# Routed mixture: plain fp32 products, all gathers before all scatters, rows turned two experts ahead, loads within the first stage

## The chip, the cores and the metric

The kernel runs on one core of one Trainium2 chip. The metric is device time in microseconds, the median over runs. The core has a matrix engine (PE, with weight loads listed as PEld), a vector engine (DVE), a scalar engine (ACT), GpSimd (POOL) and SyncE (SP), which only issues transfers here. The engines run their own instruction lists in order and wait for each other by semaphores.

## What is computed

A chain of six layers over x of 2048 tokens by 128: routed mixture, linear attention of second order, routed mixture, dense mixture, attention, dense mixture. The change is in the routed mixture, which runs twice (first and third stage). Cut to what matters:

```python
probs = softmax(x @ Wr);  w_topk, e_topk = top_k(probs, 2)
pos = rank of each choice within its expert;  keep = pos < 512
buf[e, pos] = x                                  # 8 experts x 512 rows x 128
h = rms(buf, norm_w)
gate = gelu(h @ Wg);  up = h @ Wu                # 128 -> 256 each
buf_out = (gate * up) @ Wd + buf
combined = x + sum over the two choices of w * buf_out[e, pos]
fout = gelu(rms(x) @ fWg) * (rms(x) @ fWu) @ fWd + x
out = where(a choice was dropped, fout, combined)
```

## The kernel before

A routed mixture (`routed_block`) is one block in which each engine has a hand-written list. It works in three parts.

In the opening x is normalised (`layer_norm`: DVE makes statistics and rows xr, PE transposes them, ACT copies them out as xT), the router's logits are multiplied on PE (`logits`, L708), and DVE works out softmax, the two best experts, each row's place in its expert and the index tables `to_row` and `from_row` (`route_logits` to `route_index`). The rows xr are stored to DRAM (`kept_rows`) by SP. Beside this runs an overflow network over all tokens ("first": `first_up`, `first_step`, `first_hidden`, `first_down`), in four chunks of 512 tokens.

In the middle come the eight experts. For expert e GpSimd fetches its 512 rows with four indirect transfers (`gather`, L300) into one of GB = 4 tiles `xg`. PE turns them (`turn_rows`, L672), ACT makes the high part `xghi` (`high_rows`, L376) and DVE the low part `xglo` (`low_rows`, L542). Each product is made of three passes in the rounded type fp32r: high by high, high by low, low by high (`up`, L685 to L687, 512 columns; `down`, L700 to L702, 128 columns). The weights too are split into high and low parts: by ACT (`split`, `split_down`) and by DVE (`rest_up`, `rest_down`), for the first two sets by GpSimd (`rest_of_weights`). ACT takes the Gelu (`step`, L383), DVE multiplies (`hidden`, L566), both split the result again (L387, L572). `down` leaves the output in PSUM, ACT copies it to one of two tiles `ys` (`rows_out`, L393), and GpSimd sends its 512 rows to `slot_rows` with four indirect transfers (`scatter`, L308). `rows_out` of expert e waits until the scatter of expert e - 2, which used the same tile, has landed. GpSimd's list sets the order: gathers of experts 1 to 4, then a scatter of e and a gather of e + 4 in turn, at the end four scatters.

```python
            for e in range(1, GB + 1):
                gather(e)
            ...
            for e in range(1, SEQ):
                scatter(e)
                if e + GB < SEQ:
                    gather(e + GB)
```

PE's list for the experts is `turn_rows(e + 1)`, `up(e + 1)`, `down(e)`; ACT's is `high_rows`, `split`, `step` of the next expert, then `split_down` and `rows_out` of this one.

In the tail SP waits for all scatters and loads `slot_rows` back (L282), ACT weighs the rows (`weigh_rows`) and DVE adds them to x (`combine`).

Ahead of the first stage stands a block of its own (L2141 to L2151) in which SP issues 19 loads: four pieces of x, the identity and the small constants. All engines meet before and after each block.

Of the kernel before, what the change touches and what calls it, by code (L numbers as in the profile page):

```python
# [24 lines left out]
P = 128  # L25
# [128 lines left out]
def routed_block(nc, g, tag, weights, kept_rows, slot_rows):  # L154
# [5 lines left out]
    GB = 4  # L160
    FAR = 2.0 * NE * CAP
    clear = not g["cleared"]
    g["cleared"] = True
    with ExitStack() as c:
# [6 lines left out]
        pool_norm, act_norm, dve_norm, pe_norm, rms, s_xT, s_xlo, s_xr = layer_norm(nc, g, sb, sem, "A")  # L171
# [30 lines left out]
        hhi = [sb(f"hhi{i}", [P, F, CAP], F32R) for i in range(2)]  # L202
        hlo = [sb(f"hlo{i}", [P, F, CAP], F32R) for i in range(2)]
# [6 lines left out]
        s_raw = [sem(f"s_raw{i}") for i in range(2)]  # L210
        s_scaled = sem("s_scaled")
        s_uphi = sem("s_uphi")
        s_uplo = sem("s_uplo")
        s_dnhi = sem("s_dnhi")
        s_dnlo = sem("s_dnlo")
# [17 lines left out]
        s_xghi = sem("s_xghi")  # L233
        s_xglo = sem("s_xglo")
# [3 lines left out]
        s_hhi = sem("s_hhi")  # L238
        s_hlo = sem("s_hlo")
# [16 lines left out]
        FIRST_OUT = (0, 1, 0, 2)  # L256

        @block.sync
        def _(sp):
            def load(n):  # L260
                if n >= 2:
                    sp.wait_ge(s_uplo, n - 1)
                    sp.wait_ge(s_dnlo, n - 1)
                sp.dma_start(raw[n % 2][:], weights[n]).then_inc(s_raw[n % 2], 16)

            load(0)
            load(1)
# [9 lines left out]
            for n in range(2, SEQ):  # L277
                load(n)
# [7 lines left out]
        def _(pool):  # L286
            def rest_of_weights(n):
                pool.wait_ge(s_scaled, n + 1)
                pool.wait_ge(s_uphi, n + 1)
                pool.tensor_tensor(uplo[n][:], scaled[:], uphi[n][:].bitcast(F32), ALU.subtract).then_inc(s_uplo, 1)  # L290
                pool.wait_ge(s_dnhi, n + 1)
                pool.tensor_tensor(dnlo[n][:], raw[n][:, UP:UP + F * P], dnhi[n][:].bitcast(F32),
                                   ALU.subtract).then_inc(s_dnlo, 1)

# [20 lines left out]
            if clear:  # L315
# [24 lines left out]
        def _(act):  # L340
            def split(n):
                act.wait_ge(s_raw[n % 2], 16 * (n // 2 + 1))
                norm = raw[n % 2][:, WC - 8:WC - 7]
                if n < 2:
                    if n:
                        act.wait_ge(s_uplo, 1)
                    act.activation(scaled[:], raw[n % 2][:, 0:UP], ACT.Copy, scale=norm).then_inc(s_scaled, 1)
                else:
                    act.wait_ge(s_ring, 2 * NC if n == 2 else 2 * NC + 4 * (n - 2))
                act.activation(uphi[n % 2][:], raw[n % 2][:, 0:UP], ACT.Copy, scale=norm).then_inc(s_uphi, 1)  # L350

            def split_down(n):
                if n >= 2:
                    act.wait_ge(s_down, NC if n == 2 else NC + n - 2)
# [1937 lines left out]
```

## Time and profile before

| what | value |
|---|---|
| median of 3 runs | 1421.05 us (1418.32 to 1434.24) |
| the profiled execution, its own time | 1430.32 us |
| its span, first to last instruction | 1428.5 us |
| granted PE clock, mean share of full speed | 0.89 |
| busy: PE, DVE, ACT, GpSimd | 1206.2, 929.0, 756.2, 401.9 us |
| first routed mixture with the loading block | 0 to 161.9 us |
| second routed mixture | 505.2 to 654.9 us |

All rows are of one profiled execution. Times in a row are microseconds from the span's start unless ns stands there. A shape "128x512" is partitions by elements. In a timeline, "[3.83 <-issue]" is the time for which the engine was idle before the instruction and what ended it. PEclk is the share of the full clock (2.4 GHz) granted to PE, on average over the stretch; 0.50 is 1.2 GHz throughout.

### The profile page before, as it was taken

How to read it: one execution, taken by the hardware profiler on the slowest of the kernel's cores; microseconds unless marked ns; L12 is line 12 of the kernel's file. 1: busy time of each engine (PE TensorE's matmuls, PEld its weight loads, DVE VectorE, ACT ScalarE, POOL GpSimd, SP SyncE). 2: the span in 40 equal slices, each digit the busy share in tenths (PEclk: the TensorE clock that was granted, in tenths of full speed). 3: DMA queues.
4: the chain of work that ended last, by engine and by line, in shares of the span. 5: the costliest groups of instructions: out<-in, count | busy, mean ns of one | idle time of the engine just before them, and what ended most of it. 6: DMA issues, size and time to landing. Idle time of an engine off the chain costs nothing. (4 is left out here: it accounts for less than half of the span.)

```text
span 1428.5 us, 20964 instructions
## 1 busy us (share of the span) xinstructions
PE 1206.2 (84%) x7330; PEld 924.9 (65%) x7330; DVE 929.0 (65%) x1580; ACT 756.2 (53%) x1335; POOL 401.9 (28%) x370
## 2 busy tenths in 40 slices
PE   4676299999999967743999999569999878999998
PEld 3565178787878855642877777445666546767776
DVE  5654667574857675537678877734554546789786
ACT  3243543444434334425888888313333336888885
POOL 1566200000000026652146535300000002186445
PEclk9688599999999967875999999757898997999999
DMA  5121300000000022221000000100000000000001
GB/s 168 42 82 54 123 1 2 0 0 0 0 0 0 0 75 59 77 70 55 15 15 19 27 15 15 60 0 1 1 1 2 1 31 1 26 20 15 30 15 30
DMA packets 19815, 41.01 MB, mean 29 GB/s; under 512 B 4515, under 2 KB 9415, under 8 KB 19617
## 3 DMA queue, kind: packets, MB, share of 16 engines
q1 hardware_dynamic: 15648, 31.94, 6.9%
q0 software_dynamic: 4096, 8.16, 2.0%
q8 instruction: 40, 0.66, 0.2%
q14 instruction: 31, 0.25, 0.1%
HBM read 30.89 MB, written 9.44 MB: 28 GB/s over the span
## 5 line engine op out<-in xcount | busy, mean ns | idle before, releaser
L858 DVE TENSOR_TENSOR m_hlo<-m_hid,m_hhi 128x512 fp32r<-128x512 f32 x288 | 304.5, 1091 | 88.2 <-ACT m_hhi L1144 86.3
L1143 ACT ACTIVATE m_hid<-PS,m_raw 128x512 f32<-128x512 f32 x288 | 202.7, 704 | 45.5 <-PE PS L1004 44.1
L1144 ACT ACTIVATE m_hhi<-PS,m_raw 128x512 fp32r<-128x512 f32 x288 | 204.1, 709 | 0.0
L64 POOL MEMSET m_eps_ln<- 128x1 f32 x4 | 0.4, 98 | 605.7 <-POOLq L1381 326.6
L1014 PE MATMUL PS<-m_hhi,m_dnhi 128*128 128x512 f32 x288 | 119.1, 413 | 3.0 <-DVE m_hlo L858 2.8
L1002 PE MATMUL PS<-xhi,m_uphi 128*128 128x512 f32 x288 | 119.1, 413 | 0.6 <-ACT m_hhi L1144 0.6
L140 PE MATMUL PS<-ident,xr 128*128 128x128 f32 x96 | 29.1, 453 | 105.8 <-DVE xr L128 105.8
L1003 PE MATMUL PS<-xlo,m_uphi 128*128 128x512 f32 x288 | 115.2, 400 | 0.0
L1004 PE MATMUL PS<-xhi,m_uplo 128*128 128x512 f32 x288 | 115.0, 399 | 0.0
L955 POOL TENSOR_TENSOR m_acc<-m_acc,m_part 128x512 f32<-128x512 f32 x56 | 77.3, 1380 | 132.0 <-DVE m_part L1302 131.2
L1016 PE MATMUL PS<-m_hlo,m_dnhi 128*128 128x512 f32 x288 | 114.3, 397 | 0.0
L1015 PE MATMUL PS<-m_hhi,m_dnlo 128*128 128x512 f32 x288 | 114.2, 397 | 0.0
L1766 ACT ACTIVATE a_PT<-PS 128x768 f32<-128x768 f32 x64 | 51.9, 811 | 105.3 <-PE PS L1993 105.2
L1466 ACT ACTIVATE h_Ahi<-h_Am 128x512 fp32r<-128x512 f32 x64 | 40.4, 631 | 119.9 <-DVE h_Am L1504 119.9
L1819 DVE TENSOR_REDUCE a_nmax<-PS 128x6 f32<-128x768 f32 x64 | 61.3, 959 | 62.0 <-PE PS L1964 62.0
L1504 DVE TENSOR_TENSOR h_Am<-PS,tri 128x384 f32<-128x384 f32 x128 | 65.3, 552 | 50.8 <-PE PS L1595 50.8
L140 PEld LDWEIGHTS PS<-ident,xr 128*128 128x128 f32 x96 | 17.9, 194 | 115.5 <-DVE xr L128 93.8
L1504 DVE TENSOR_TENSOR h_Wm<-PS,tri 128x384 f32<-128x384 f32 x128 | 68.9, 555 | 17.4 <-PE PS L1608 17.4
L308 POOL DMA_INDIRECT slot_rows<-m_ys,m_to_row x64 | 66.4, 1038 | 39.2 <-ACT m_ys L393 21.5
L300 POOL DMA_INDIRECT m_xg<-kept_rows,m_from_row x64 | 66.1, 1034 | 39.5 <-DVE m_from_row L513 20.6
L1014 PEld LDWEIGHTS PS<-m_hhi,m_dnhi 128*128 128x128 f32 x288 | 55.2, 192 | 27.3 <-DVE m_hlo L858 9.8
L1002 PEld LDWEIGHTS PS<-xhi,m_uphi 128*128 128x128 f32 x288 | 55.3, 192 | 21.3 <-issue 7.2
(346 smaller groups left out, 3096.5 us busy)
## 6 DMA issues: line engine op xcount, KB each, us to landing
m_raw<-in_mixB SPq DMA_DIRECT2D x18, 516.0 KB, 3.3
m_raw<-in_mixA SPq DMA_DIRECT2D x18, 388.0 KB, 3.2
m_Y<-slot_rows SPq DMA_DIRECT2D x8, 512.0 KB, 5.1
kept_rows<-xr SPq DMA_DIRECT2D x8, 256.0 KB, 2.4
slot_rows<-m_zero SPq DMA_DIRECT2D x4, 512.0 KB, 4.2
x<-in_x SPq DMA_DIRECT2D x4, 256.0 KB, 4.4
m_xg<-kept_rows,m_from_row POOLq DMA_INDIRECT x64, 2.7
slot_rows<-m_ys,m_to_row POOLq DMA_INDIRECT x64, 2.3
```

The costliest lines, as they stand in the source:

```text
L308: pool.indirect_dma_start(slot_rows, bass.IndirectOffsetOnAxis(ap=to_row[:, col:col + 1], axis=0), ys[e % 2][:, j * P:(j + 1) * P], None, ...
L858: engine.tensor_tensor(hlo[k % 2][:, m, :], hid[k % 2][:, m, :], hhi[k % 2][:, m, :].bitcast(F32), ALU.subtract).then_inc(s_lo, 1)
L955: pool.tensor_tensor(acc[:, cols], acc[:, cols], part[k % 2][:], ALU.add).then_inc(s_acc, 1)
L1002: pe.matmul(bank, uphi[i][:, w], g["xhi"][:, group(k)], start=True, stop=False)
L1003: pe.matmul(bank, uphi[i][:, w], g["xlo"][:, group(k)], start=False, stop=False)
L1004: pe.matmul(bank, uplo[i][:, w], g["xhi"][:, group(k)], start=False, stop=True).then_inc(s_ring, 1)
L1014: pe.matmul(bank, dnhi[i][:, w], hhi[k % 2][:, f, :], start=f == 0, stop=False)
L1015: pe.matmul(bank, dnlo[i][:, w], hhi[k % 2][:, f, :], start=False, stop=False)
L1016: ins = pe.matmul(bank, dnhi[i][:, w], hlo[k % 2][:, f, :], start=False, stop=f == nf - 1)
L1143: act.activation(hid[k % 2][:, m, :], src, ACT.Gelu_apprx_tanh, bias=bias)
L1144: act.activation(hhi[k % 2][:, m, :], src, ACT.Gelu_apprx_tanh, bias=bias).then_inc(s_gelu, 1)
L1504: dve.tensor_tensor(dst[u % len(dst)][:, h, :], PS[:, bank + h, 0:BLK], g["tri"][:], ALU.mult).then_inc(done, 1)
```

## The change

Products in the routed mixture are made in plain fp32, one instruction each, straight from the loaded weights (`raw`, three tiles instead of two) and from unsplit rows. All high and low parts, and the instructions that make them, go. The scale of the expert's norm, which was multiplied into the weights, is applied when ACT copies the turned rows (`rows_in`, tile `xe`); only the overflow network still has scaled weights (`first_w`). GB is 8, so that `gather` of all experts precedes every `scatter`. PE's list becomes `up(e + 1)`, `turn_rows(e + 2)`, `down(e)`, and ACT's `gelu(e + 1)`, `rows_in(e + 2)`, `rows_out(e)`. A weight load waits only for the `down` that last read its tile. The loading block goes; its loads are issued by SP at the head of the first routed mixture, x and the router's weights first, then three sets of expert weights, then the small constants.

```diff
-    GB = 4
+    GB = 8
+    RB = 3
     FAR = 2.0 * NE * CAP
+    FIRST_OUT = (0, 1, 0, 2)
...
-        pool_norm, act_norm, dve_norm, pe_norm, rms, s_xT, s_xlo, s_xr = layer_norm(nc, g, sb, sem, "A")
+        pool_norm, act_norm, dve_norm, pe_norm, rms, s_xT, _, s_xr = layer_norm(nc, g, sb, sem, "A", split=False)
...
-        raw = [sb(f"raw{i}", [P, WC]) for i in range(2)]
-        scaled = sb("scaled", [P, UP])
-        uphi = [sb(f"uphi{i}", [P, UP], F32R) for i in range(2)]
-        uplo = [sb(f"uplo{i}", [P, UP], F32R) for i in range(2)]
-        dnhi = [sb(f"dnhi{i}", [P, F * P], F32R) for i in range(2)]
-        dnlo = [sb(f"dnlo{i}", [P, F * P], F32R) for i in range(2)]
+        raw = [sb(f"raw{i}", [P, WC]) for i in range(RB)]
+        first_w = sb("first_w", [P, 2 * P])
         xg = [sb(f"xg{i}", [P, ST, P]) for i in range(GB)]
-        xghi = [sb(f"xghi{i}", [P, CAP], F32R) for i in range(2)]
-        xglo = [sb(f"xglo{i}", [P, CAP], F32R) for i in range(2)]
+        xe = [sb(f"xe{i}", [P, CAP]) for i in range(2)]
...
-                if n >= 2:
-                    sp.wait_ge(s_uplo, n - 1)
-                    sp.wait_ge(s_dnlo, n - 1)
-                sp.dma_start(raw[n % 2][:], weights[n]).then_inc(s_raw[n % 2], 16)
-
-            load(0)
-            load(1)
+                if n >= RB:
+                    sp.wait_ge(s_down, NC + n - RB)
+                sp.dma_start(raw[n % RB][:], weights[n]).then_inc(s_raw[n % RB], 16)
+
+            if clear:
+                g["load_x"](sp)
+            for n in range(RB):
+                load(n)
+            if clear:
+                g["load_small"](sp)
...
-            rest_of_weights(0)
-            pool.wait_ge(s_hhi, 1)
-            pool.tensor_tensor(hlo[0][:, 0, :], hid[0][:, 0, :], hhi[0][:, 0, :].bitcast(F32),
-                               ALU.subtract).then_inc(s_hlo, 1)
-            pool.wait_ge(s_sel, 1)
-            rest_of_weights(1)
...
+            def first_weights():
+                act.wait_ge(s_raw[0], 16)
+                norm = raw[0][:, WC - 8:WC - 7]
+                for i in range(2):
+                    act.activation(first_w[:, i * P:(i + 1) * P], raw[0][:, 2 * i * P:(2 * i + 1) * P], ACT.Copy,
+                                   scale=norm).then_inc(s_first_w, 1)
...
-            def high_rows(e):
+            def rows_in(e):
                 act.wait_ge(s_xt, e)
+                act.wait_ge(s_raw[e % RB], landed(e))
                 if e > 2:
                     act.wait_ge(s_ring, 2 * NC + 4 * (e - 2))
-                act.activation(xghi[e % 2][:], PS[:, e % 2, :], ACT.Copy).then_inc(s_xghi, 1)
-
-            def step(e):
+                act.activation(xe[e % 2][:], PS[:, e % 2, :], ACT.Copy,
+                               scale=raw[e % RB][:, WC - 8:WC - 7]).then_inc(s_xe, 1)
+
+            def gelu(e):
...
-            high_rows(1)
-            split(2)
-            step(1)
+            rows_in(1)
+            gelu(1)
             first_out(NC - 1)
-            high_rows(2)
-            split_down(2)
+            rows_in(2)
             rows_out(1)
-            split(3)
-            step(2)
-            split_down(3)
+            gelu(2)
+            rows_in(3)
             for e in range(2, SEQ):
                 if e + 1 < SEQ:
-                    high_rows(e + 1)
-                    if e + 2 < SEQ:
-                        split(e + 2)
-                    step(e + 1)
+                    gelu(e + 1)
                 if e + 2 < SEQ:
-                    split_down(e + 2)
+                    rows_in(e + 2)
                 rows_out(e)
...
-            def low_rows(e):
-                dve.wait_ge(s_xghi, e)
-                dve.tensor_tensor(xglo[e % 2][:], PS[:, e % 2, :], xghi[e % 2][:].bitcast(F32),
-                                  ALU.subtract).then_inc(s_xglo, 1)
...
-                    pe.matmul(bank, uphi[0][:, w], g["xhi"][:, cols], start=True, stop=False)
-                    pe.matmul(bank, uphi[0][:, w], g["xlo"][:, cols], start=False, stop=False)
-                    pe.matmul(bank, uplo[0][:, w], g["xhi"][:, cols], start=False, stop=True).then_inc(s_ring, 1)
...
-                pe.wait_ge(s_uplo, e + 1)
-                pe.wait_ge(s_xglo, e)
+                pe.wait_ge(s_xe, e)
+                pe.wait_ge(s_raw[e % RB], landed(e))
                 for m in range(4):
                     if m % 2 == 0:
                         pe.wait_ge(s_gelu, feats(e - 1) + m // 2 + 1 if e > 1 else NC - 1 + m // 2)
                     else:
                         pe.wait_ge(s_gu, feats(e - 1) + m // 2 + 1 if e > 1 else NC - 1 + m // 2)
                     f = m // 2 + 2 * (m % 2)
-                    w, bank = slice(f * P, (f + 1) * P), PS[:, 4 + m, :]
-                    pe.matmul(bank, uphi[e % 2][:, w], xghi[e % 2][:], start=True, stop=False)
-                    pe.matmul(bank, uphi[e % 2][:, w], xglo[e % 2][:], start=False, stop=False)
-                    pe.matmul(bank, uplo[e % 2][:, w], xghi[e % 2][:], start=False, stop=True).then_inc(s_ring, 1)
+                    pe.matmul(PS[:, 4 + m, :], raw[e % RB][:, f * P:(f + 1) * P], xe[e % 2][:],
+                              start=True, stop=True).then_inc(s_ring, 1)
...
-                        pe.matmul(out, hhi[e % 2][:, f, cols], dnhi[e % 2][:, w], start=f == 0, stop=False)
-                        pe.matmul(out, hhi[e % 2][:, f, cols], dnlo[e % 2][:, w], start=False, stop=False)
-                        ins = pe.matmul(out, hlo[e % 2][:, f, cols], dnhi[e % 2][:, w], start=False, stop=f == F - 1)
+                        ins = pe.matmul(out, hid[e % 2][:, f, j * P:(j + 1) * P],
+                                        raw[e % RB][:, UP + f * P:UP + (f + 1) * P], start=f == 0, stop=f == F - 1)
...
-            pe.wait_ge(s_idx, 4)
             down(1)
             up(2)
+            turn_rows(3)
             for e in range(2, SEQ):
                 if e + 1 < SEQ:
-                    turn_rows(e + 1)
                     up(e + 1)
+                if e + 2 < SEQ:
+                    turn_rows(e + 2)
                 down(e)
...
+        def load_x(sp):
+            given = a["x"].rearrange(tokens, p=P)
+            for k in range(NC):
+                sp.dma_start(g["x"][:, 4 * k:4 * k + 4, :], given[:, 4 * k:4 * k + 4, :]).then_inc(g["s_x"][k], 16)
+                if k == 1:
+                    sp.dma_start(g["ident"][:], a["ident"]).then_inc(g["s_ident"], 16)
+            sp.dma_start(g["routerA"][:], a["routerA"]).then_inc(g["s_router"], 16)
+
+        def load_small(sp):
+            for name in small:
+                if name not in ("ident", "routerA"):
+                    sp.dma_start(g[name][:], a[name]).then_inc(s_in, 16)
```

GpSimd's list at the experts of the first mixture (m1_xg: gathered rows, m1_ys: output rows), before and then now:

```order
L300 DMA m1_xg3<-kept_rows,m1_from_row 128x128 x4
L300 DMA m1_xg0<-kept_rows,m1_from_row 128x128 x4
L308 DMA slot_rows<-m1_ys1,m1_to_row 4096x128 x4
L300 DMA m1_xg1<-kept_rows,m1_from_row 128x128 x4
L308 DMA slot_rows<-m1_ys0,m1_to_row 4096x128 x4
L300 DMA m1_xg2<-kept_rows,m1_from_row 128x128 x4
L308 DMA slot_rows<-m1_ys1,m1_to_row 4096x128 x4
L300 DMA m1_xg3<-kept_rows,m1_from_row 128x128 x4
```

```order
L284 DMA m1_xg6<-kept_rows,m1_from_row 128x128 x4
L284 DMA m1_xg7<-kept_rows,m1_from_row 128x128 x4
L284 DMA m1_xg0<-kept_rows,m1_from_row 128x128 x4
L292 DMA slot_rows<-m1_ys1,m1_to_row 4096x128 x4
L292 DMA slot_rows<-m1_ys0,m1_to_row 4096x128 x4
L292 DMA slot_rows<-m1_ys1,m1_to_row 4096x128 x4
L292 DMA slot_rows<-m1_ys0,m1_to_row 4096x128 x4
L292 DMA slot_rows<-m1_ys1,m1_to_row 4096x128 x4
```

The eight groups of scatters, which stood between gathers from expert 5 on, now follow the last gather.

PE's list around expert 2 before (L701 and L702 end `down`, L672 turns rows, L685 to L687 are the passes of `up`), and around experts 3 to 5 now (L598 `down`, L584 `up`, L572 `turn_rows`):

```order
L701 MATMUL PS<-m1_dnlo0,m1_hhi0 128x128
L702 MATMUL PS<-m1_dnhi0,m1_hlo0 128x128
L672 MATMUL PS<-ident,m1_xg2 128x128 x4
L685 MATMUL PS<-m1_xghi0,m1_uphi0 128x512
L686 MATMUL PS<-m1_xglo0,m1_uphi0 128x512
L687 MATMUL PS<-m1_xghi0,m1_uplo0 128x512
```

```order
L598 MATMUL PS<-m1_raw2,m1_hid0 128x128 x8
L584 MATMUL PS<-m1_xe0,m1_raw1 128x512 x4
L572 MATMUL PS<-ident,m1_xg5 128x128 x4
L598 MATMUL PS<-m1_raw0,m1_hid1 128x128 x8
L584 MATMUL PS<-m1_xe1,m1_raw2 128x512 x4
L572 MATMUL PS<-ident,m1_xg6 128x128 x4
L598 MATMUL PS<-m1_raw1,m1_hid0 128x128 x8
```

The product of an expert stood right behind the turn of its rows; now the eight products of an older expert's `down` stand between.

GpSimd's list up to its first subtraction, before in the opening of the first mixture, and now in the second stage (names with h_):

```order
L320 CAST placeb<-place 128x128
L320 CAST lanesb<-lanes 128x32
L320 CAST markb<-mark 128x32
L290 ISA
L290 TENSOR_TENSOR m_uplo<-m_scaled,m_uphi 128x512
L292 TENSOR_TENSOR m_dnlo<-m_raw,m_dnhi 128x256
L323 TENSOR_TENSOR m_hlo<-m_hid,m_hhi 128x512
```

```order
L166 UNCONDITIONAL_BRANCH
L1329 UNCONDITIONAL_BRANCH
L64 MEMSET h_eps_ln 128x1
L65 MEMSET h_eps_rms 128x1
L1335 ISA
L1335 TENSOR_TENSOR h_wloq<-h_wq,h_whiq 128x256
L1335 TENSOR_TENSOR h_wlok<-h_wk,h_whik 128x256
```

The row ISA stands ahead of the first TENSOR_TENSOR of the program, and has moved with it to the second stage.

## Rows read from the trace of the kernel before

**Rows 1.** Stretches: us, busy of PE, PEld, DVE, ACT, POOL, PEclk, DMA, GB/s.

```profile
0.00:13.66 13.66, 0.00 (x0) 0.00 (x0) 3.19 (x16) 1.49 (x2) 3.44 (x13) 1.00 0.63 169
...
49.86:145.54 95.68, 68.26 (x364) 58.99 (x363) 45.99 (x96) 37.84 (x69) 66.50 (x64) 0.80 0.22 64
145.54:161.90 16.36, 0.00 (x0) 0.00 (x0) 8.73 (x24) 9.45 (x32) 0.01 (x1) 0.50 0.38 132
...
542.00:637.00 95.00, 66.77 (x365) 57.52 (x363) 46.23 (x96) 37.84 (x69) 66.08 (x64) 0.82 0.22 64
637.00:654.90 17.90, 0.00 (x0) 0.00 (x0) 8.72 (x24) 9.45 (x32) 0.00 (x1) 0.50 0.34 120
```

**Rows 2.** Timeline of GpSimd (POOL): start, duration, engine, line, operation, idle before.

```profile
49.86 1.23 POOL L300 DMA_INDIRECT m_xg<-kept_rows,m_from_row  x1 [10.36 <-DVE m_from_row L513]
...
69.91 0.99 POOL L300 DMA_INDIRECT m_xg<-kept_rows,m_from_row  x1 [0.30 <-issue]
...
135.43 1.10 POOL L308 DMA_INDIRECT slot_rows<-m_ys,m_to_row  x1 [4.60 <-ACT m_ys L393]
...
144.56 0.98 POOL L308 DMA_INDIRECT slot_rows<-m_ys,m_to_row  x1 [0.31 <-issue]
...
542.00 1.06 POOL L300 DMA_INDIRECT m_xg<-kept_rows,m_from_row  x1 [10.26 <-DVE m_from_row L513]
...
636.02 0.98 POOL L308 DMA_INDIRECT slot_rows<-m_ys,m_to_row  x1 [0.30 <-issue]
```

**Rows 3.** Waits between 49.8 and 145.6 us: total, times, longest.

```profile
POOL slot_rows L308 <- ACT m_ys L393: 10.6, 3, 4.6
```

**Rows 4.** Timeline of PE in the first routed mixture.

```profile
74.62 0.60 PE L672 MATMUL PS<-ident,m_xg 128*128 128x128 f32 x4
79.05 0.47 PE L685 MATMUL PS<-m_xghi,m_uphi 128*128 128x512 f32 x1 [3.83 <-issue]
...
110.12 0.39 PE L685 MATMUL PS<-m_xghi,m_uphi 128*128 128x512 f32 x1
110.35 0.39 PE L686 MATMUL PS<-m_xglo,m_uphi 128*128 128x512 f32 x1
```

**Rows 5.** Timeline of the DMA issues on SP, end of the first routed mixture.

```profile
146.86 1.75 SPq L282 DMA_DIRECT2D m_Y<-slot_rows  x4
```

**Rows 6.** Groups of ACT's instructions by form, 49.8 to 145.6 us.

```profile
L393 ACT ACTIVATE m_ys<-PS 128x512 f32<-128x512 f32 x8 | 4.7, 586 | 6.5 <-PE PS L702 6.5
```

**Rows 7.** Timeline of PE in two later stages, plain fp32 products.

```profile
300.02 0.39 PE L1607 MATMUL PS<-h_Am 128*128 128x128 f32 x2
300.24 0.39 PE L1608 MATMUL PS<-h_Am 128*128 128x128 f32 x2
...
923.40 1.06 PE L1916 MATMUL PS<-xT,a_w 128*128 128x256 f32 x2
924.26 1.06 PE L1917 MATMUL PS<-xT,a_wrot 128*128 128x256 f32 x2
```

**Rows 8.** Timeline of the opening: SP, DVE and PE.

```profile
1.78 1.52 SPq L2146 DMA_DIRECT2D x<-in_x  x3
...
10.47 3.00 DVE L99 BATCH_NORM_STATS2 st<-x 128x6 f32<-128x128 f32 x15 [10.47 <-PEq L2141]
...
13.38 0.28 DVE L100 BATCH_NORM_STATS2 st<-x 128x6 f32<-128x128 f32 x1
...
24.75 3.42 PE L708 MATMUL PS<-routerA,xT 128*128 128x8 f32 x16
...
34.85 0.23 PE L727 MATMUL PS<-m_sel,strictb 128*128 128x128 bf16 x1 [1.58 <-DVE m_sel L476]
```

**Rows 9.** The line that loads x (L2146): issue to landing.

```profile
DMA to landing us min/median/max: 2.9/4.4/4.8
```

**Rows 10.** Timeline of GpSimd: first subtractions of two stages.

```profile
27.44 1.26 POOL L290 TENSOR_TENSOR m_uplo<-m_scaled,m_uphi 128x512 fp32r<-128x512 f32 x1 [12.56 <-ACT m_uphi L350]
...
169.73 0.72 POOL L1436 TENSOR_TENSOR h_wloq<-h_wq,h_whiq 128x256 fp32r<-128x256 f32 x1 [7.70 <-DVE xr L128]
```

More of the change, by code:

```diff
@@ L208, in routed_block @@
         zero = sb("zero", [P, 2 * ST * P]) if clear else None
[L210 to L215, printed above, removed]
+        s_raw = [sem(f"s_raw{i}") for i in range(RB)]
+        s_first_w = sem("s_first_w")
         s_rows = sem("s_rows")
@@ L254, in uses, with landed @@
             return (e + 1) // 2
-        FIRST_OUT = (0, 1, 0, 2)
+        def landed(n):
+            return 16 * (n // RB + 1)
         @block.sync
@@ L276, in _ @@
                     sp.dma_start(by_lane[:, k * 2 * ST * P:(k + 1) * 2 * ST * P], zero[:]).then_inc(s_zero, 16)
-            for n in range(2, SEQ):
+            for n in range(RB, SEQ):
                 load(n)
@@ L567, in hidden @@
                                       ALU.mult).then_inc(s_gu, 1)
-            def rests(e):
-                for m in range(F):
-                    dve.wait_ge(s_hhi, feats(e) + m + 1)
-                    dve.tensor_tensor(hlo[e % 2][:, m, :], hid[e % 2][:, m, :], hhi[e % 2][:, m, :].bitcast(F32),
-                                      ALU.subtract).then_inc(s_hlo, 1)
             def residual(e):
@@ L607, in _ @@
             route_index()
-            first_rest(1)
             first_hidden(2)
-            first_rest(2)
             first_hidden(3)
-            low_rows(1)
-            first_rest(3)
-            rest_up(2)
+            route_weights()
             hidden(1)
-            rests(1)
-            low_rows(2)
-            route_weights()
-            rest_down(2)
-            for e in range(1, SEQ):
+            hidden(2)
+            residual(1)
+            for e in range(2, SEQ):
                 if e + 1 < SEQ:
-                    if e > 1:
-                        low_rows(e + 1)
-                    if e + 2 < SEQ:
-                        rest_up(e + 2)
                     hidden(e + 1)
-                    rests(e + 1)
-                if e + 2 < SEQ:
-                    rest_down(e + 2)
                 residual(e)
@@ L658, in first_down @@
                 for t in range(4):
[L659 to L662 removed]
+                    ins = pe.matmul(PS[:, FIRST_OUT[k], t * P:(t + 1) * P], hid[k % 2][:, 0, t * P:(t + 1) * P],
+                                    raw[0][:, UP:UP + P], start=True, stop=True)
                 ins.then_inc(s_down, 1)
@@ L2129, in macaron @@
         g["s_ident"] = ctx.enter_context(nc.semaphore("s_ident"))
+        g["s_router"] = ctx.enter_context(nc.semaphore("s_router"))
         g["s_in"] = s_in
-        g["all_in"] = 16 * (len(small) - 1)
+        g["all_in"] = 16 * (len(small) - 2)
         tokens = "(t p) d -> p t d"
@@ L2139, in macaron @@
         g["sem"] = sem
-        with nc.Block() as block:
-            @block.sync
-            def _(sp):
-                given = a["x"].rearrange(tokens, p=P)
-                for k in range(NC):
-                    sp.dma_start(g["x"][:, 4 * k:4 * k + 4, :], given[:, 4 * k:4 * k + 4, :]).then_inc(g["s_x"][k], 16)
-                    if k == 0:
-                        sp.dma_start(g["ident"][:], a["ident"]).then_inc(g["s_ident"], 16)
-                for name in small:
-                    if name != "ident":
-                        sp.dma_start(g[name][:], a[name]).then_inc(s_in, 16)
+        def load_x(sp):
[9 more added lines that the diff above has]
+                    sp.dma_start(g[name][:], a[name]).then_inc(s_in, 16)
+        g["load_x"], g["load_small"] = load_x, load_small
         def mixture(kind, tag, out=None):
```

108 lines of the change are left out of this document (23 added, 85 removed).

## The prediction

> **What bounds the kernel now.** I read the busy times by stretch first [rows 1]. The change touches the two routed mixtures. Each has an opening that ends when the routing table is known (at 49.86 us in the first mixture, at 542.0 in the second), a middle of 95.68 and 95.0 us, and a tail of 16.4 and 17.9 us. No engine looks full in the middle by its share: of 95.68 us PE is busy for 68.26, GpSimd (POOL) for 66.50, DVE and ACT for less than half. So the share does not tell, and I read GpSimd's instructions one after another [rows 2]. The reader is to see that the middle begins with a gather at 49.86 and ends with a scatter, at 144.56 + 0.98. Between lie 64 indirect transfers, each of them issued by GpSimd. The 16 gathers at the front start 20.05 us apart from first to last, 1.337 us each; the last eight scatters start 9.13 us apart, 1.304 us each. At these rates 64 transfers take 32 x 1.337 + 31 x 1.304 + 0.98 = 84.2 us, so their issue alone fills 84 of the 95.68 us. The waits [rows 3] give most of the rest: 10.6 us in three waits for output rows (m_ys) that ACT had not copied yet. Those are late because of PE [rows 4]: it turns an expert's gathered rows at 74.62 and starts that expert's product at 79.05 only, 3.83 us idle, since the turned rows must first pass ACT and DVE (high and low part) and PE has nothing queued in between. The opening of the first mixture is a chain on DVE and PE behind the loading of x; the tail waits for the last scatter [rows 5] and then only loads and adds.
>
> **The change part by part.** Durations are those of the profiled execution, 1430.32 us (span 1428.5); the median of the runs is 1421.05, 9.3 us less, and I carry the differences over unscaled.
>
> *Gathers ahead of scatters.* The count of transfers stays 64 for each mixture, so GpSimd's 84.2 us stay. What can go are its waits. After the change 32 gathers run without a wait, since each expert has a tile of its own: 32 x 1.337 = 42.8 us. Then come scatters, four to an expert, 4 x 1.304 = 5.2 us an expert, provided that each expert's output rows are there in time. That proviso is the heart of the sum. Only two output tiles exist, so ACT's copy for expert 3 waits until expert 1 has been scattered. ACT works in order: behind that copy are queued the Gelus of expert 5, the row copy of expert 6 and so on, and PE waits for those.
>
> So let S be the start of the first scatter. By then PE is done with experts 1 to 4. A transfer lands 2.3 us after it starts (144.56 to the issue on SP at 146.86, [rows 2, 5]). ACT copies expert 3 out from S + 3.9 + 2.3 = 6.2; then come two Gelus and one row copy, at some 0.6 us each [rows 6], and PE starts expert 6 at about S + 8.7.
>
> What PE needs for an expert I take from plain fp32 rows of other stages [rows 7]. A plain product shows as two records. Pairs of 256 columns start 0.86 us apart at the low clock, so a record is 0.43; a one-pass product of 512 columns takes 0.23 us at the high clock (110.12 to 110.35, [rows 4]), and I take a plain record of 256 columns as the same. A plain product of 512 columns then takes 4 x 0.23 = 0.92 us at 2.4 GHz and 4 x 0.43 = 1.7 us at 1.2 GHz. Of 128 columns the two records take 0.22 us (300.02 to 300.24), and 0.43 at the low clock (16 records in 3.42 us, [rows 8]). An expert has 4 wide products, 4 turns (0.6 us by the row at 74.62, 1.2 at half the clock) and 8 narrow products: 3.7 + 0.6 + 1.8 = 6.1 us warm, 6.8 + 1.2 + 3.4 = 11.4 us cold. Before, 12 wide passes of 0.23 and 24 narrow ones of 0.11 made 2.8 and 2.6: the wide products become dearer by a third, the narrow ones cheaper by a third.
>
> With PE's first burst taken cold and the rest warm, PE multiplies expert 6 from S + 8.7 to 15.5, then turns a tile and finishes expert 5 at 17.9; its copy ends at 18.5. Each further expert adds 6.1 us, the last ones less, as nothing is left to turn: the copies of experts 5 to 8 end at S + 18.5, 24.6, 30.1 and 32.9 (the last when its tile is free), and the scatters want them at 20.9, 26.1, 31.3 and 36.5. All are in time, by 1.2 us or more. So GpSimd bounds the whole middle: 84.2 us in place of 95.68 and 95.0, **-11.5 and -10.8 us**. Bounds: 83 us each if the longer transfers among the 16 are gone (-2.4 together), and no gain if PE stays cold (below).
>
> *Work taken out.* The splits on ACT, DVE and GpSimd lie beside GpSimd's transfers; nothing in the new sum waits for them, so by themselves they are worth nothing. Turning rows two experts ahead puts narrow products between a turn and the product that needs it; that removes PE's 3.83 us, and its worth is in the sum already.
>
> *The opening.* DVE's statistics start at 10.47, when the whole loading stage has been issued, and end at 13.66 [rows 8]. x's last issue starts near 2.8 us (the third of the row at 1.78), and the longest landing is 4.8 [rows 9]: 7.6. With four tiles at 0.2 (15 between 10.47 and 13.38) and 0.1 to start, the statistics end at 8.5: **-5.2 us**. Three weight loads of 0.4 MB now follow x in the queue. If they shared its bandwidth evenly, 2.2 MB at the 169 GB/s of [rows 1] would land at 13 us and the gain would be 0; at best x lands after 4.4, -5.6. I take -5.2, since x stands ahead in the queue. The small constants come last: 2.8 MB at 169 GB/s is 17 us, and GpSimd's seven casts end near 19; DVE wants them after the exponentials, not before 28.17 - 5.2 = 23.0, so they are covered. PE's logits end at 28.17 (24.75 + 3.42); the two first products, 8 plain records at 0.86, end 6.8 us later when cold, 35.0, against the start of the rank product at 34.85. Against that goes PE's wait for a second copy of the rows. I take 0, bounds -0.2 to +0.4 a mixture.
>
> *A moved set-up.* The order shows a set-up row (ISA) of GpSimd, ahead of its first subtraction, moved from the opening, where 12.56 us of waiting covered it, into the next stage, where 7.7 us do [rows 10]. I take 0; at worst 12.56 - 7.7 = +4.9.
>
> **Sum:** -11.5 - 10.8 - 5.2 = -27.5, so 1402.8 for the profiled execution and **1393.6** on the median.
>
> **The rivals.**
>
> *PE stays at 1.2 GHz in the scatter half.* For it: the granted clock was only 0.80 in the first middle and 0.50 in the tail where PE idles [rows 1], and PE now idles for longer before it resumes. Against it: from S + 8.7 on it has work without a gap. An expert then takes 11.4 us: the copy of expert 5 ends at S + 20.7 (in time), of 6 at 32.1 (6.0 late), of 7 at 42.3, and the scatters end at S + 52.4 instead of 41.4. The middles are 95.2 us: gains of 0.5 and -0.2, with the opening -5.5, so 1416.
> The Trainium skill, "TensorE: Matmul & The Clock Gate", section "HAM oscillation — how this bites in real kernels", says that bursts of products between waits for transfers are slowed down again at each wait; by that rule the loop that waits for scatters would stay slow, which is this rival. The trace agrees that a stretch without products stands at the low level (0.50 in the tail).
>
> *PE becomes the bound (slower).* If plain records did not overlap, each would cost its whole duration: 1.06 us for a pair of 256 columns less the step of 0.43 leaves 0.63 for one, so 1.26 for 512 columns; 0.39 less 0.11 leaves 0.28 for 128 columns, 0.56 at half the clock. An expert takes 8 x 1.26 + 1.2 + 16 x 0.56 = 20.3 us, the scatters end at S + 83, and each middle is 126 us: +30.3 and +31.0, less 5.2, so 1477. It decides from about 11.4 us of PE time an expert, where the gain is gone. Against it: the pairs overlap at both clocks [rows 7].
>
> *The opening is not shortened*, because x lands no earlier among the weights: -22.3, so 1399.
>
> **How the numbers follow.** Forecast 0.75; cold PE 0.14; PE the bound 0.03; opening not shortened 0.08. The forecast's own range is 1388 (clean transfers, and a median as low against this sum as the lowest run, 2.7 us) to 1404 (set-up uncovered, some late copies). The range reaches into the cold case, which may hold for a part of the experts: 1386 to 1412. One per cent, about what a measurement of this kernel can tell from no change, ends at 1406.8: faster 0.84 (the forecast, the third rival and the milder part of the first, less some for what I do not see), same 0.12, slower 0.04.
>
> **What would show it.** Right: 64 indirect transfers in about 84 us in both mixtures, gathers 1.3 us apart, scatters that wait for no output tile, PE idle before expert 6, DVE's statistics over by 8.5 us. Wrong: gaps over 1 us between groups of four scatters, with the granted clock near 0.5 beside them (first rival) or near 1 (second); statistics past 10 us; GpSimd's first subtraction of the next stage later than 7.8 us after that stage starts. If transfers issued 32 in a row stood further apart than 1.34 us, the whole sum would be off.

## The result, and the profile after

The changed kernel takes 1382.3 us (median; 1378.83 to 1399.58), the kernel before on the same chip 1423.77: a ratio of 0.9692, 95% interval 0.9616 to 0.9768. The ratio is not that of these two medians, because it leaves out the one slow run of 1399.58 us. Five more rounds gave 0.9707 (0.9662 to 0.9752). The forecast was 1393.6 with a range from 1386: the direction holds, the time is below the range.

The profiled execution took 1378.83 us, its span 1377.0. Its stretches, in the columns of [rows 1]:

```profile
41.59:124.77 83.18, 55.19 (x254) 35.20 (x253) 21.77 (x56) 22.20 (x37) 63.97 (x64) 0.85 0.26 78
...
483.11:517.11 34.00, 22.01 (x116) 16.25 (x117) 23.68 (x67) 8.45 (x15) 3.88 (x11) 0.63 0.19 66
517.11:599.91 82.80, 55.99 (x255) 35.16 (x253) 21.65 (x56) 22.16 (x37) 63.59 (x64) 0.85 0.26 78
```

The middles went from 95.68 and 95.0 us to 83.18 and 82.8. DVE's last statistics in the first opening, beside [rows 8]:

```profile
8.02 0.27 DVE L100 BATCH_NORM_STATS2 st<-x 128x6 f32<-128x128 f32 x1
```

GpSimd's timeline answers to [rows 2] and [rows 10]:

```profile
41.59 1.23 POOL L284 DMA_INDIRECT m_xg<-kept_rows,m_from_row  x1 [25.96 <-DVE m_from_row L467]
...
82.29 1.00 POOL L284 DMA_INDIRECT m_xg<-kept_rows,m_from_row  x1 [0.30 <-issue]
83.59 1.02 POOL L292 DMA_INDIRECT slot_rows<-m_ys,m_to_row  x1 [0.30 <-issue]
...
123.79 0.98 POOL L292 DMA_INDIRECT slot_rows<-m_ys,m_to_row  x1 [0.30 <-issue]
...
149.25 0.72 POOL L1335 TENSOR_TENSOR h_wloq<-h_wq,h_whiq 128x256 fp32r<-128x256 f32 x1 [7.68 <-DVE xr L128]
```

The 32 gathers start 1.313 us apart ((82.29 - 41.59) / 31), the 32 scatters 1.297 ((123.79 - 83.59) / 31). GpSimd's waits in this stretch (columns as in [rows 3]) name no output row any more; what is left of them, for gathers and scatters alike, is a step of 0.3 between two issues:

```profile
POOL slot_rows L292 <- issue: 9.8, 32, 0.3
```

PE's timeline answers to [rows 4]:

```profile
92.06 5.55 PE L584 MATMUL PS<-m_xe,m_raw 128*128 128x512 f32 x8 [12.31 <-ACT m_xe L342]
...
99.67 3.60 PE L584 MATMUL PS<-m_xe,m_raw 128*128 128x512 f32 x8
103.11 0.60 PE L572 MATMUL PS<-ident,m_xg 128*128 128x128 f32 x4
103.55 1.95 PE L598 MATMUL PS<-m_raw,m_hid 128*128 128x128 f32 x16
105.33 3.60 PE L584 MATMUL PS<-m_xe,m_raw 128*128 128x512 f32 x8
```

PE idles for 12.31 us and resumes with expert 6 at 92.06, 8.5 us after the first scatter, its first products in part at the low clock (5.55 us for what then takes 3.60). From there an expert takes 105.33 - 99.67 = 5.66 us, and the gap between turn and product of [rows 4] is gone.

The difference of the two profiled executions, 51.5 us, stretch by stretch:

| stretch | before | after | difference | forecast |
|---|---|---|---|---|
| to the end of the statistics | 13.66 | 8.29 | -5.4 | -5.2 |
| from there to the first gather | 36.2 | 33.3 | -2.9 | 0 |
| first middle | 95.68 | 83.18 | -12.5 | -11.5 |
| first tail | 16.4 | 16.7 | +0.3 | 0 |
| second opening | 36.8 | 34.0 | -2.8 | 0 |
| second middle | 95.0 | 82.8 | -12.2 | -10.8 |
| second tail | 17.9 | 17.7 | -0.2 | 0 |
| **both mixtures** | | | **-35.7** | **-27.5** |
| attention | 262.75 | 251.38 | -11.4 | 0 |
| linear attention, two dense mixtures | 854.1 | 849.7 | -4.4 | 0 |

So there are two questions: what the 8.2 us in the mixtures are that the forecast lacks, and whether attention, whose code is untouched, became faster.

### The profile page after: what moved, and what is told of

Same layout as the page of the kernel before. It is cut to its first block and busy times, and to the rows that moved or that the text cites. A ratio compares the mean times of both kernels' runs of the same rounds, so it can differ in the third digit from the quotient of the medians.

```text
span 1377.0 us, 20243 instructions
## 1 busy us (share of the span) xinstructions
PE 1165.1 (85%) x7090; PEld 858.3 (62%) x7090; DVE 869.8 (63%) x1490; ACT 714.5 (52%) x1251; POOL 390.2 (28%) x368
## 5 line engine op out<-in xcount | busy, mean ns | idle before, releaser
L284 POOL DMA_INDIRECT m_xg<-kept_rows,m_from_row x64 | 64.3, 1005 | 75.0 <-DVE m_from_row L467 56.1
L584 PE MATMUL PS<-m_xe,m_raw 128*128 128x512 f32 x128 | 63.2, 640 | 25.9 <-ACT m_xe L342 25.9
L491 DVE TENSOR_TENSOR m_hid<-m_gate,PS 128x512 f32<-128x512 f32 x32 | 21.7, 687 | 87.6 <-ACT m_gate L350 40.7
L913 PEld LDWEIGHTS PS<-m_hhi,m_dnhi 128*128 128x128 f32 x288 | 54.7, 190 | 27.5 <-DVE m_hlo L757 9.3
```

The lines of the kernel that those rows point to most:

```text
L284: pool.indirect_dma_start(xg[e % GB][:, j, :], None, kept_rows, bass.IndirectOffsetOnAxis(ap=from_row[:, col:col + 1], axis=0), bounds_che ...
L913: pe.matmul(bank, dnhi[i][:, w], hhi[k % 2][:, f, :], start=f == 0, stop=False)
```

## The experiments

Theory: (1) the openings became shorter because GpSimd's splits had held up DVE's small operations; (2) the middles' gain comes from the shorter way of an expert without splits as much as from the order; (3) attention's 11.4 us are the clock of one execution. Rivals: the forecast's own steps (work beside the path is worth nothing; the order carries the middle), and a real gain in the later stages. A stretch of the changed kernel repeats within some 0.5 us (its middles took 83.18 and 82.80 us in one profile, 83.13 and 82.85 in another), a whole run only within 1%, so most of these runs are read by stretch. The variants have one profile each, with both mixtures in it.

### Both kernels once more

No edit.

> The changed kernel once more, with five rounds against the kernel before. Theory: the change is worth what its two routed mixtures lost in the first pair of profiles, 20.5 + 15.2 = 35.7 us (to the start of the second stage, and over the third), and the 11.4 us that the attention stage lost there is the granted clock of that one execution of the kernel before (0.83 against 0.87). Then the median difference is 34 to 39 us, a ratio of 0.973 to 0.976, and this profile has the same mixtures within 0.5 us (middles 83.2 and 82.8). Rival: the later stages did become faster; then the difference is 45 to 52 us, a ratio near 0.965.

> The kernel before once more, for its profile beside the one above. Theory: its attention stage, from its first load to the load of the next stage, takes 251 to 254 us in an execution whose clock stays up there, as after the change (251.4), and 262.75 in the first profile is clock; both routed mixtures repeat within 1 us (first stage 161.9, third 149.7). Rival: attention takes 260 us or more again, so that what the change does to it is real.

Measured: 1389.69 us against 1429.14 in the medians. Attention in the changed kernel's second profile, then the first middle and attention in that of before (columns of [rows 1]):

```profile
871.98:1136.23 264.25, 221.24 (x1776) 146.86 (x1776) 124.69 (x242) 84.75 (x128) 4.35 (x7) 0.81 0.03 9
```

```profile
50.27:150.37 100.10, 71.84 (x364) 61.33 (x363) 45.97 (x96) 37.87 (x69) 67.27 (x64) 0.77 0.20 61
...
914.99:1177.93 262.94, 220.30 (x1776) 146.28 (x1776) 124.78 (x242) 84.75 (x128) 4.30 (x7) 0.82 0.03 9
```

Attention takes 264.25 us in the changed kernel too, at a granted clock of 0.81; over all profiles of this study it lies between 251.4 (0.87) and 276.3 (0.76), and the longest belongs to a variant of the changed kernel. Expected of before was 251 to 254, which did not come; but the changed kernel's 264 says the same more strongly: the 11.4 us are clock. The mean over the eleven profiles of the changed kernel and its variants is 262.0 us, over the three of the kernel before and its variant 261.8. The other untouched stages, 4.4 us in the table, take 849.7 to 852.9 us in the eleven and 852.1 to 854.2 in the three; whether some 2 us of that are real stays open. The mixtures of the changed kernel repeat. Those of before do not: its first middle was 100.10 us this time, as GpSimd waited 14.8 us for output rows in place of 10.6, and PE's granted clock there was 0.77 in place of 0.80. So the first and the second mixture of this pair differ by 25.7 + 16.3 = 42.0 us where the first pair had 35.7, and the measured medians differ by 39.5. The ratio lies below the range expected for it: the theory took the kernel before at its luckier execution, as the forecast had.

### GpSimd's work put back beside DVE

Edit to the changed kernel (the second run has memsets in the same places):

```
+            pool.wait_ge(s_lg, 1)
+            pool.tensor_tensor(pad[1][:, 0:2 * P], pad[0][:, 0:2 * P], pad[0][:, 2 * P:4 * P], ALU.subtract)
+            pool.wait_ge(s_cum, 1)
+            pool.memset(pad[1][:, 2 * P:4 * P], 0.0)
+            pool.tensor_tensor(pad[2][:], pad[0][:], pad[0][:], ALU.subtract)
...
             pool.wait_ge(s_rows, 16 * NC)
```

> The changed kernel with GpSimd work put back into both openings: one tensor_tensor of 256 columns when the logits are scaled, and after the rank product two of 512 and one of 256 columns, on tiles that nothing else uses; they read and write SBUF. Theory: GpSimd's operations hold up DVE's small ones on the route chain (two-input operations, casts and scalar operations wait for the end of GpSimd's current one). Then DVE's subtraction of the maximum goes from 0.29 to about 0.68, the product of pick and slot from 0.43 to about 1.3, the cast and the mask from 0.18 to 0.4 to 0.7 each, and the stretch from the end of the statistics to the first gather grows from 33.3 to 35 to 36 us, in the second mixture from 34.0 to 35.7 to 36.5. Rival (the prediction's own step): work beside the chain is worth nothing, 33.3 and 34.0 within 0.2, and the 2.8 us came from the splits of ACT and DVE in the norm. The middles stay at 83 us by both.

> As the run before, but the GpSimd work put back is memsets, which write SBUF and read nothing, at the same places and some 0.6 and 2.5 us long. Theory (the rule of the Trainium skill, SBUF — State Buffer, Who interferes with whom): two-input operations of DVE stay at 0.29 and 0.43, as a memset does not read; the cast and the mask may wait if they run in a mode with two ports, 0.18 to 0.4 to 1.0 each, if the memsets still run then: 33.3 to 33.8 to 34.8 us. Rival: any GpSimd operation holds up any DVE operation, 35 to 36 us as with the reads. Second rival: nothing is held up, 33.3.

First the kernels before and after, in the first opening. DVE before (start, duration, line):

```profile
28.85 0.68 DVE L456 TENSOR_TENSOR m_lg<-m_lg,m_mx 128x128 f32<-128x128 f32 x1
...
36.31 1.37 DVE L484 TENSOR_TENSOR m_at<-m_pick,m_adj 128x256 f32<-128x256 f32 x1
37.72 0.42 DVE L485 TENSOR_REDUCE m_slot<-m_at 128x32 f32<-128x256 f32 x1
38.17 0.68 DVE L486 CAST m_whole<-m_slot 128x32 int32<-128x32 f32 x1
38.89 0.65 DVE L487 TENSOR_SCALAR m_low<-m_whole 128x32 int32<-128x32 int32 x1
```

GpSimd beside it, before:

```profile
28.66 0.73 POOL L292 TENSOR_TENSOR m_dnlo<-m_raw,m_dnhi 128x256 fp32r<-128x256 f32 x1
36.14 1.26 POOL L323 TENSOR_TENSOR m_hlo<-m_hid,m_hhi 128x512 fp32r<-128x512 f32 x1 [6.75 <-ACT m_hhi L365]
37.36 1.46 POOL L290 TENSOR_TENSOR m_uplo<-m_scaled,m_uphi 128x512 fp32r<-128x512 f32 x1
38.78 0.71 POOL L292 TENSOR_TENSOR m_dnlo<-m_raw,m_dnhi 128x256 fp32r<-128x256 f32 x1
```

DVE after, the same operations:

```profile
22.89 0.29 DVE L410 TENSOR_TENSOR m_lg<-m_lg,m_mx 128x128 f32<-128x128 f32 x1
...
29.95 0.43 DVE L438 TENSOR_TENSOR m_at<-m_pick,m_adj 128x256 f32<-128x256 f32 x1
30.41 0.42 DVE L439 TENSOR_REDUCE m_slot<-m_at 128x32 f32<-128x256 f32 x1
30.87 0.18 DVE L440 CAST m_whole<-m_slot 128x32 int32<-128x32 f32 x1
31.08 0.18 DVE L441 TENSOR_SCALAR m_low<-m_whole 128x32 int32<-128x32 int32 x1
```

Four of the five lost 0.39 + 0.94 + 0.50 + 0.47 = 2.3 us, and each of the four had begun while GpSimd was at work and ended 0.03 to 0.28 us after an operation of GpSimd ended (38.17 + 0.68 = 38.85 after 37.36 + 1.46 = 38.82). The reduction, in the same place, had lost nothing. With GpSimd's reads put back, GpSimd and DVE:

```profile
30.13 1.04 POOL L313 TENSOR_TENSOR m_pad<-m_pad 128x512 f32<-128x512 f32 x1
31.13 1.22 POOL L314 TENSOR_TENSOR m_pad<-m_pad 128x512 f32<-128x512 f32 x1
...
30.48 0.97 DVE L449 TENSOR_TENSOR m_at<-m_pick,m_adj 128x256 f32<-128x256 f32 x1
31.48 0.42 DVE L450 TENSOR_REDUCE m_slot<-m_at 128x32 f32<-128x256 f32 x1
31.93 0.45 DVE L451 CAST m_whole<-m_slot 128x32 int32<-128x32 f32 x1
```

And with memsets:

```profile
29.46 0.95 POOL L310 MEMSET m_pad<- 128x1024 f32 x1
30.35 0.95 POOL L311 MEMSET m_pad<- 128x1024 f32 x1
31.24 0.56 POOL L312 MEMSET m_pad<- 128x512 f32 x1
...
29.83 0.42 DVE L446 TENSOR_TENSOR m_at<-m_pick,m_adj 128x256 f32<-128x256 f32 x1
30.29 0.42 DVE L447 TENSOR_REDUCE m_slot<-m_at 128x32 f32<-128x256 f32 x1
30.74 0.60 DVE L448 CAST m_whole<-m_slot 128x32 int32<-128x32 f32 x1
31.37 0.46 DVE L449 TENSOR_SCALAR m_low<-m_whole 128x32 int32<-128x32 int32 x1
```

Reads: the stretch from the statistics to the first gather grows from 33.3 to 34.9 us, the second opening from 34.0 to 35.6, both just short of what was expected, as the two-input operation took 0.97 us and not 1.3. Memsets: 34.0 and 34.7; the two-input operation and the reduction stay at 0.42, the cast and the mask (0.18 each without GpSimd's work) do not. So the forecast's step falls. This is the rule of the Trainium skill, "SBUF — State Buffer", section "Who interferes with whom": DVE and GpSimd share a pair of ports, held for a whole instruction; a DVE operation with two inputs in SBUF waits for a GpSimd operation that reads SBUF and not for one that only writes it, a cast or a scalar operation in a two-port mode waits for either, a reduction for neither. The rows above agree in each of these cases.

### The order of the transfers and the turns

Four kernels: four gather tiles for eight in the changed kernel (GpSimd's order of before), rows turned one expert ahead, both, and eight tiles for four in the kernel before.

```
-    GB = 8
+    GB = 4
...
                 if e + 1 < SEQ:
+                    turn_rows(e + 1)
                     up(e + 1)
-                if e + 2 < SEQ:
-                    turn_rows(e + 2)
                 down(e)
```

> The changed kernel with four gather tiles in place of eight, so that GpSimd's order is that of before (16 gathers, then scatters and gathers by turns). Theory: what took GpSimd's waits away is the shorter way of an expert (four hops less without the splits, 5.7 us of PE an expert after the change), and the order is not needed: the rows of expert 7 are the only ones late, by half a us, and the middles are 83 to 86 us. Rival (the prediction's sum, which gives the whole gain of the middle to the order): the waits for output rows come back, 90 to 96 us.

> The changed kernel with all gathers ahead, but rows turned one expert ahead as before (on PE and in ACT's order). Theory: with the gathers ahead the last experts have only 5.2 us each between their scatters; with the turn and its copy in front of each product an expert takes about 7.1 us, so the rows of experts 6 to 8 come 2 to 6 us late and the middles are 86 to 91 us. Rival: PE has slack enough, 83 us, and turning two ahead is worth nothing.

> The changed kernel with both orders of before: four gather tiles and rows turned one ahead; the plain fp32 products and the new loads stay. Theory: by turns an expert has 10.4 us between its scatters until the last four, so one ahead is enough there, and the middles are 83 to 87 us: the products alone carry the gain. Rival: the waits of before come back, 92 to 96 us, and the orders carry it.

> The kernel before with eight gather tiles in place of four, and nothing else: all 32 gathers ahead of all 32 scatters, with the split products and rows turned one ahead. Theory: the order alone is worth little or harms, as the last experts then want their rows every 5.2 us and the split products take some 9 to 10 us an expert: middles of 92 to 100 us against 95.7 and 95.0. Rival (the prediction's step): the gathers ahead remove the waits, 84 to 88 us. The opening stays at 49.9 us by both.

| kernel | first, second middle | waits for output rows, first middle |
|---|---|---|
| before, two profiles | 95.7, 95.0; 100.1, 96.0 | 10.6; 14.8 |
| before, gathers ahead | 98.9, 101.4 | 16.0 |
| after, both orders of before | 84.4, 84.0 | 1.6 |
| after, GpSimd's order of before | 85.3, 84.8 | 1.9 |
| after, one ahead | 89.2, 88.3 | 7.5 |
| after | 83.2, 82.8 | 0 |

The theory holds in all four, but for the second middle of the kernel before with the gathers ahead, 101.4, which lies above its 92 to 100. With both orders of before, the plain products (their splits gone, and a third tile for weights, which was not tried apart) bring the middle from 95.7 to 84.4; the gathers ahead without them bring nothing. Of the two orders neither helps alone. Rows turned two ahead under GpSimd's order of before cost 0.8 to 0.9 us, little for one profile: an expert's last product stands behind a turn that waits for a later gather, which by turns comes late (PE waited 2.6 to 3.1 us for gathered rows before four turns). The gathers ahead with rows turned one ahead cost 4.4 to 4.8 us. What decides is how long an expert takes against how soon its scatter is wanted: every 10.4 us by turns, every 5.2 us once the gathers are over. In the kernel before with the gathers ahead, one of the last experts takes 9.86 us, as the stretch between two of its waiting scatters and PE's timeline within it show:

```profile
119.62:129.48 9.86, 7.66 (x40) 6.51 (x40) 5.41 (x12) 4.06 (x8) 4.05 (x4) 0.83 0.08 25
```

```profile
112.27 0.48 PE L685 MATMUL PS<-m_xghi,m_uphi 128*128 128x512 f32 x1 [2.21 <-issue]
...
114.89 0.39 PE L687 MATMUL PS<-m_xghi,m_uplo 128*128 128x512 f32 x1
...
120.58 0.47 PE L685 MATMUL PS<-m_xghi,m_uphi 128*128 128x512 f32 x1 [2.20 <-issue]
...
121.25 0.63 PE L687 MATMUL PS<-m_xghi,m_uplo 128*128 128x512 f32 x1
121.68 0.63 PE L685 MATMUL PS<-m_xghi,m_uphi 128*128 128x512 f32 x1
...
124.75 0.39 PE L687 MATMUL PS<-m_xghi,m_uplo 128*128 128x512 f32 x1
```

PE idles 2.20 us while ACT and DVE make the high and low rows (the 3.83 us of [rows 4] were the longest such gap there). After the gap most of the twelve products step by 0.43 us (121.25 to 121.68), and the last starts 4.17 us after the first (120.58 to 124.75). One expert earlier, after a gap as long, the twelve stay at the full clock, 2.62 us from first to last (112.27 to 114.89). So the clock falls after most gaps and not after all: in the first middle of the kernel before 45 of 88 steps between such products were longer than 0.35 us in its first profile, 62 in its second. The Trainium skill, "TensorE: Matmul & The Clock Gate", section "HAM oscillation — how this bites in real kernels", tells of products that are slowed down again at each wait for a transfer; the forecast had quoted it for its first rival. Here it is the kernel before whose clock comes and goes, and its waits are for ACT and DVE. The changed kernel with one ahead has gaps too, but of 0.83 us between its last experts, and stays at 1.00 there:

```profile
106.88:113.63 6.75, 5.92 (x29) 3.77 (x30) 2.43 (x6) 2.37 (x4) 3.93 (x5) 1.00 0.23 77
```

```profile
106.74 3.70 PE L582 MATMUL PS<-m_xe,m_raw 128*128 128x512 f32 x8 [0.83 <-ACT m_xe L342]
```

An expert takes 6.75 us there, 1.5 more than its scatters, and four groups of scatters wait up to 1.9 us each, 7.5 us in all.

### The loading stage, and PE made dearer

```
+        with nc.Block() as block:
+            @block.sync
+            def _(sp):
+                load_x(sp)
+                load_small(sp)
...
+                    pe.matmul(PS[:, 4 + m, :], raw[e % RB][:, f * P:(f + 1) * P], xe[e % 2][:], start=True, stop=True)
```

> The changed kernel with its loads of x and of the small tensors in a stage of their own ahead of the first mixture, as before. Theory: the statistics end at 13.7 us again in place of 8.2, the first gather moves by the same 5.4 us, from 41.5 to 46.9, and nothing else changes (route 33.3, middles 83, second opening 34.0). Rival: part of the opening's gain came from other edits, and the first gather moves by under 4 us.

> The changed kernel with each of the four wide products of an expert computed twice, into the same place, so that an expert costs PE some 9.2 us in place of 5.7. Theory: GpSimd bounds the middle only while PE's expert stays near the 5.2 us between the last scatters; with 9.2 us the rows of experts 5 to 8 come late and the middles are 88 to 93 us. Rival (the prediction's price, by which PE decides from about 11.4 us an expert and the rest is slack): within 2 us of 83.

With the loading stage the statistics end at 13.65 us and the first gather starts at 47.5, 6.0 later than without (41.5 in the second profile of the changed kernel): 5.5 by the loads, and 0.5 as GpSimd's memsets now stand beside DVE's scaling of the variance (0.64 us in place of 0.17). The middles stay at 83.2 and 82.8.

With doubled products an expert takes 9.1 us of PE at the full clock, and the middles are 93.5 and 93.4 us, just above the 88 to 93 expected. GpSimd waits 12.0 us for output rows in the first.

### Two versions that go further

```
+            for _ in range(4):
+                pe.matmul(PS[:, 3, :], g["ident"][:], x[:, 0:4, :].rearrange("p t d -> p (t d)"), start=True, stop=True)
             for k in range(NC):
                 pe_norm(pe, range(4 * k, 4 * k + 4))
...
+            if not clear:
+                pool.wait_ge(s_lg, 1)
             for i in range(GB):
                 pool.memset(xg[i][:], 0.0).then_inc(s_blank, 1)
```

The first two added lines are the first version (its wait for the first piece of x is left out here); the second version adds the last two.

> The changed kernel with four more products ahead of the turns of x in both openings (identity by 512 columns of x, into a place that is overwritten later; the result is not used), to see what the openings owe to TensorE's clock: PE's turns and logits take 1.09 us for four and 0.21 us a record in both openings, and PE is busy without a gap from the first turn to the last logit, some 10.4 us. Theory: these run at the low level because PE stood idle before; with the products ahead they run at the high one, and the stretch from the end of the statistics to the first gather shortens by 2 to 5 us in each mixture (33.3 to 28 to 31, 34.0 to 29 to 32). Rival: the weight loads or the copies set the pace, and nothing changes, or the products end too late and cost 0 to 2 us in the first mixture.

> The kernel with the warming products (run e11_warm), and in the second mixture GpSimd's eight memsets of the gather tiles wait until the logits are scaled, in place of standing at the start of the stage (3.82 us from 483.17 in the changed kernel). Theory: DVE's scaling of the variance there takes 1.13 us where the first opening shows 0.17, since it starts beside these memsets and waits for them; moved beside the two-input operations and reductions of the route, which a memset does not hold up, they cost nothing, and the second opening goes from 30.9 to 29.8 to 30.2 us. Rival: the 1.13 us has another cause, 30.9 again, or the memsets hold up what now stands beside them, 31 to 32. The whole: some 43 to 49 us below the kernel before by the mixtures, a ratio of 0.966 to 0.970.

PE's first logits with the warming products (the changed kernel without them takes 1.81 us for the same 8 records, shown in the last section):

```profile
13.09 0.96 PE L605 MATMUL PS<-routerA,xT 128*128 128x8 f32 x8
```

The openings go from 41.5 and 34.0 us to 37.8 and 30.9. With the memsets moved, DVE and GpSimd in the second opening:

```profile
481.43 0.17 DVE L107 TENSOR_SCALAR m_var<-m_m 128x16 f32<-128x16 f32 x1
...
491.81 3.77 POOL L300 MEMSET m_xg<- 128x512 f32 x8 [11.12 <-DVE m_lg L409]
```

The variance takes 0.17 us in place of 1.13, and the second opening is 30.1 us. The two versions ran at 1377.28 (ratio 0.9646, 0.9595 to 0.9696) and 1375.98 us (0.9683, 0.9633 to 0.9733). Against the changed kernel's second profile the second one's mixtures are shorter by 3.6 + 3.4 = 7.0 us (137.2 to the second stage, 130.8 for the third, against 140.8 and 134.2); whole times cannot tell that gain, the intervals overlap.

## Why the prediction was right and wrong

*The middle's size* was right: GpSimd bounds it with 64 transfers, 83 us against 84.2. The rest of that term, 2.4 us for both, is the bound it had named, longer transfers that are gone: the 64 kept GpSimd busy for 66.5 and 66.1 us [rows 1] and now for 64.0 and 63.6. With both orders of before they take 64.3 and 64.1, so most of this went with the splits; what had made the transfers longer, no run shows. The size does not ask what took the waits away, so it came out although the next step was wrong; that much was luck. The steps inside held: PE resumes at S + 8.5 (8.7 forecast), first at the low clock, then at the full one; an expert takes 5.66 us (6.1); the copies of experts 5 to 8 end at S + 17.2 to 32.8 (18.5 to 32.9).

*What the middle's gain hangs on* was wrong. "Gathers ahead of scatters" was given the whole gain, the work taken out none. The runs give 95.7 to 84.4 to the plain products with their third weight tile, and at most the last 1.2 us to the two orders together; the gathers ahead alone did not shorten the middles of the kernel before (98.9 and 101.4, against 95.0 to 100.1).

*"By themselves they are worth nothing"* is the step that failed in the sum. The splits taken out were worth 2.9 and 2.8 us in the openings: of the first, 2.3 by DVE's wait for GpSimd (shown by putting the work back, 1.65 us for a part of it), the other 0.6 in the norm and the logits, where ACT copies each block once and not twice (not tried apart). The text had looked at what waits for the splits, and not at what they hold up. Of the 8.2 us that the mixtures gained beyond the forecast, 5.7 are this step and 2.4 the transfers.

*The base* was the second fault: one execution of before stood for all. Its first middle took 95.7 and 100.1 us, with PE's granted clock at 0.80 and 0.77; the changed kernel's took 83.2 and 83.1, because GpSimd waits for no output row. The measured medians differ by 4 to 6 us more than the first pair's mixtures (41.5 and 39.5 against 35.7); the second pair's 42.0 fits that, but how often each length of before occurs was not measured, and up to some 2 us may lie in the other stages.

*The opening's loads*: -5.4 against -5.2. x lands first although three weight loads stand behind it in the queue, so the third rival falls. *The moved set-up*: the first subtraction of the next stage comes 7.68 us after its idle time began, as the 7.70 of [rows 10]; 0, as taken.

*The rivals.* PE did not stay slow in the scatter half. PE as the bound does exist, but its price was off: it was to decide from 11.4 us an expert, and with 9.1 us the gain is almost gone (93.5). PE then has no gap over 0.8 us from 60 us on, and GpSimd waits for the rows of four experts; the forecast had taken PE to be done with the first four and idle before S. With rows turned one ahead an expert of 6.75 us already costs 6 us (89.2 against 83.2); the change with its 5.66 us stays clear.

## What to carry to other kernels

Work that nothing waits for is not free if it shares a port: look at which of the other engine's operations start beside it and end with it. When a row of engines hands each piece on, ask for the time of a piece against the rate at which the last stage wants it, before and after a new order; an order that takes waits away at one rate adds them at another. And read a base from more than one execution where a stretch has gaps on PE and hangs on PE, since a clock that falls after some gaps and not after others makes that stretch vary.

## What was not expected of the hardware

In the first opening the granted clock reads 1.00, but PE's logit records take the same 0.21 us as in the second, where it reads 0.50. The changed kernel, PE's logits in both openings and a stretch of 2 us in each (columns of [rows 1]):

```profile
13.79 1.81 PE L605 MATMUL PS<-routerA,xT 128*128 128x8 f32 x8
...
489.57 1.74 PE L605 MATMUL PS<-routerA,xT 128*128 128x8 f32 x8
```

```profile
18.00:20.00 2.00, 2.00 (x12) 2.00 (x11) 0.00 (x0) 0.97 (x3) 0.00 (x0) 1.00 1.02 408
...
492.00:494.00 2.00, 2.00 (x12) 2.00 (x11) 0.00 (x0) 0.60 (x1) 0.00 (x0) 0.50 0.38 139
```

The same number of records fits into 2 us of both. With the warming products the records became shorter in both openings (8 in 0.96 us, before that 1.7 to 1.8), so the first opening did run at the low level although the column reads 1.00 there; as we read it, the column says nothing ahead of the first change of clock. Attention's granted clock, 0.76 to 0.87 from one execution to the next, moves a run by up to 25 us; what sets it stays open.
